# Message stage of a two-layer graph kernel: the product banks alternate, and half of a group's first products are issued before the previous group's last reading

## The chip, the cores and the metric

The kernel runs on one core of one Trainium2 chip. The metric is the device time of one execution in microseconds (us), taken as the median of several runs. Engines are named PE (TensorE matmul), PEld (its weight loads), DVE (VectorE), ACT (ScalarE), POOL (GpSimd) and SP (SyncE, which issues plain DMAs).

## The reference

There are 12,500 nodes with 32 features and 200,000 edges, sorted by destination. The first layer computes a message for each edge, with weights that are themselves made from the edge's 10 attributes, sums the messages per destination, adds them to x and takes a layer norm. The second layer is an attention layer over the same edges. Only the first layer's message stage is touched here. Per edge it is:

```python
y1, y2 = _sph(edge_vec)
h = 2.0 ** 0.5 * relu(emb @ W1 / 10.0 ** 0.5)          # 16 hidden values
w = (h @ W2 / 16.0 ** 0.5).reshape(E, 7, 16, 8)        # seven 16x8 weight blocks
s_out = PW_S * (einsum(xs, wa_s) + INV_SQRT3 * einsum(xv, y1, wb_s))
g_out = ...                                            # the same with wa_g, wb_g
v_out = PW_V * (... xs, y1, wc ... xv, wd ... xv, y2, we)
edge_ftr = concat([TANH_GAIN * tanh(s_out), gates * v_out]) * norm
return segment_sum(edge_ftr, edge_dst)
```

## The kernel before

Each of 125 partitions holds 1,600 consecutive edges. The message stage works on them in 40 chunks of 40 edges per partition; a chunk is ten groups, and a group is 4 x 125 = 500 edges, which lie along the free dimension on PE. That makes 400 groups. In the code `n` is the group's number over all, `k = n % 2` its parity, `gc` its place in the chunk (0 to 9). I call a group with k = 0 even and one with k = 1 odd. The outer loop's body is a turn of 20 groups, written out, and runs ten times (the first and last are unrolled with exceptions).

The work of one group, in the names used below:

- **Transposes** (line 777): PE turns the group's features (HL) so that edges lie along the free dimension, into PSUM; ACT copies them to FT[k] (line 698). They are made two groups ahead.
- **First products** (`round1`): four matmuls of 32 contraction rows each, q = 0 to 3, each on its own 32 rows of the array (line 782). Products 0 and 1 go to pair 0 of the product banks `G_ps`, products 2 and 3 to pair 1. Each product stands in the trace as two matmul records, so the four are "x8".
- **Second products** (`round2`): two more products, q = 0 and 1, again to pair 0, once it has been read.
- **Hidden** (line 802): one matmul on rows 64 to 95 for the next group's hidden values; ACT applies relu (line 702).
- **Multiplies 0, 1, 2** (line 900, DVE): each reads a pair (0, then 1, then 0 again), multiplies it with the hidden values and writes `prod`. `b_mul` counts them.
- **Reductions** (`sum_round`, line 811): PE sums `prod` of the previous two groups into R_ps; 16 matmul records are issued at the end of an even group and 8 at the end of an odd one.
- **Back** (line 822): PE transposes the result back in even groups; DVE then does lines 913, 916, 921 (even groups) and 926 (odd groups).
- DVE also does lines 886 and 890 in odd groups, for the features of a later group, and one scan (line 873 or 943, "fill" or "sums") in eight groups of ten. The groups at gc = 4 (even) and gc = 9 (odd) have no scan.
- POOL issues 8 gathers per two groups (line 640), up to ten pairs of groups ahead, held by `b_hi` (ACT's lines 691 and 692).

Every engine runs its own stream in the order in which it is written. PE's order for group n is: first products, back (even), transposes for n + 2, second products, hidden for n + 1, reductions. `round1(n)` waits until multiply 2 of group n - 1 is done (`b_mul` at 3n); `round2(n)` waits for multiply 0 of group n. DVE's order in a group is: multiply 0, multiply 1, line 926 (odd), multiply 2, then 886, scan, 890 (odd) or 913, 916, 921, scan (even).

Of the kernel before, what the change touches and what calls it, by code (L numbers as in the profile page):

```python
# [5 lines left out]
def gnn_resnorm_kernel(nc, x, src, dst, emb, vec, weight, W1, W2, attn, out):  # L6
# [19 lines left out]
    GW = GT * P  # L26
    GC = C // GT
    G2 = 2 * GC
# [65 lines left out]
    with ctx:  # L94
# [3 lines left out]
        def sem(name):  # L98
            return ctx.enter_context(nc.semaphore(name))
# [46 lines left out]
        G_ps = [ctx.enter_context(nc.psum_tensor(f"G_ps{i}", [128, 1024], f32)) for i in range(2)]  # L146
# [11 lines left out]
        def S(name):  # L158
            if name not in all_sems:
                all_sems[name] = sem(name)  # L160
            return all_sems[name]
# [4 lines left out]
        with ExitStack() as st:  # L166
# [310 lines left out]
            def first_tensor(pe):  # L477
                pe.wait_ge(S("a_id"), 2)
                pe.wait_ge(S("a_ones"), 1)
                pe.wait_ge(S("a_diag"), 1)  # L480
                for a in range(2):
                    last = nc.tensor.matmul(G_ps[0][0:P, a * 512:a * 512 + NSB // 2], ones[0:P, 0:P], blkbuf[0:P, a * NSB // 2:(a + 1) * NSB // 2], start=True, stop=True)
                last.then_inc(S("a_hrow"), 1)
                pe.wait_ge(S("a_diag"), 2)
                nc.tensor.matmul(R_ps[0:P, 0:P], ones[0:P, 0:P], diag[:, :], start=True, stop=True).then_inc(S("a_hrow"), 1)
                pe.wait_ge(S("a_w2x"), 9)
                for o in range(NR * MO):
                    last = nc.tensor.transpose(G_ps[0][:, o * HID:(o + 1) * HID], w2x[:, o * 128:(o + 1) * 128], ident[0:HID, 0:HID])
                last.then_inc(S("a_wt"), 1)
                pe.wait_ge(S("a_link"), 1)  # L490
                nc.tensor.transpose(Y_ps[0:P, 0:P], link[:, :], ident[0:P, 0:P]).then_inc(S("a_linkT"), 1)
                pe.wait_ge(S("a_sel"), 2)
                for a in range(2):
                    for b in range(4):
                        last = nc.tensor.transpose(T_ps[a][0:SELB, b * P:(b + 1) * P], (psel, ksel)[a][:, b * SELB:(b + 1) * SELB], ident[0:P, 0:P])
                    last.then_inc(S("a_selp"), 1)
# [4 lines left out]
        with ExitStack() as st:  # L501
# [52 lines left out]
            def some(n):  # L554
                return not isinstance(n, int) or n > 0
# [4 lines left out]
            with nc.Block() as block:  # L560
# [204 lines left out]
                @block.tensor  # L765
                def _(pe):
                    first_tensor(pe)
                    Tn = nc.tensor

                    def transposes(n, g, p):  # L770
                        if g % 2 == 0:
                            pe.wait_ge(S("b_hi"), p * 3 + 3)
                        if some(n):
                            pe.wait_ge(S("b_FT"), n)
                        for c in range(GT):
                            col0 = (c * 2 + g % 2) * HW
                            last = Tn.transpose(T_ps[0][:, c * P:(c + 1) * P], HL[g // 2 % 2][:, col0:col0 + HW], ident[0:P, 0:P])  # L777
                        last.then_inc(S("b_T"), 1)

                    def product(k, r, q, pair, a):  # L780
                        rows = slice(q * KF, (q + 1) * KF)
                        return Tn.matmul(G_ps[pair][:, a * 512:a * 512 + GW], wst[rows, r * 128:(r + 1) * 128], FT[k][rows, :], start=True, stop=True)  # L782

                    def round1(n, k):
                        pe.wait_ge(S("b_FT"), n + 1)
                        if some(n):
                            pe.wait_ge(S("b_mul"), n * 3)
                        product(k, 0, 0, 0, 0)
                        product(k, 0, 1, 0, 1)
                        product(k, 0, 2, 1, 1)  # L790
                        product(k, 0, 3, 1, 0).then_inc(S("b_G"), 1)

                    def round2(n, k):
                        pe.wait_ge(S("b_mul"), n * 3 + 1)
                        product(k, 1, 0, 0, 0)
                        product(k, 1, 1, 0, 1).then_inc(S("b_G2"), 1)

                    def hidden(n, k):
                        pe.wait_ge(S("b_FT"), n + 1)
                        if some(n):  # L800
                            pe.wait_ge(S("b_hid"), n)
                        Tn.matmul(T_ps[1][:, 0:GW], wst[2 * KF:3 * KF, 128:256], FT[k][2 * KF:3 * KF, :], start=True, stop=True).then_inc(S("b_H"), 1)  # L802

                    def sum_round(m, b, u):
                        if u == 0:
                            pe.wait_ge(S("b_mul"), m * 6 + 6)
                            if some(m):
                                pe.wait_ge(S("b_rt"), m)
                        for q in range(4):
                            pair, a = ((0, 0), (1, 0), (2, 0), (0, 1), (2, 1), (1, 1))[q % 2 * 3 + u]  # L810
                            last = Tn.matmul(R_ps[32 * q:32 * q + 32, 0:GW], red[:, u * KF:(u + 1) * KF],  # L811
                                             prod[b * 2 + q // 2][pair][:, a * GW:(a + 1) * GW], start=(u == 0), stop=(u == 2))
                        if u == 2:
                            last.then_inc(S("b_R"), 1)

                    def back(m):
                        pe.wait_ge(S("b_rt"), m + 1)
                        if some(m):
                            pe.wait_ge(S("b_yr"), m)
                        pe.sem_inc(S("go"), 1)  # L820
                        for c in range(GT):
                            last = Tn.transpose(Y_ps[0:P, c * 128:(c + 1) * 128], rt[:, c * P:(c + 1) * P], ident[:, :])
                        last.then_inc(S("b_Y"), 1)

                    def turn(t, first=False, last=False):
                        for g in range(G2):
                            n, k = t * G2 + g, g % 2
                            g2, p2 = (g + 2) % G2, t * RING + (g + 2) // 2
                            m, b = t * RING + g // 2 - 1, (g // 2 - 1) % 2
                            sums_due = not (first and g < 2)  # L830
                            round1(n, k)
                            if k == 0 and not (first and g < 4):
                                back(m - 1)
                            if not (last and g >= G2 - 2):
                                transposes(n + 2, g2, p2)
                            round2(n, k)
                            if not (last and g == G2 - 1):
                                hidden(n + 1, 1 - k)
                            if sums_due:
                                for u in ((0, 1), (2,))[k]:  # L840
                                    sum_round(m, b, u)

                    transposes(0, 0, 0)
                    hidden(0, 0)
                    transposes(1, 1, 0)
                    turn(0, first=True)
                    with pe.Fori(1, PAIRS - 1) as t:
                        turn(t)
                    turn(PAIRS - 1, last=True)
                    back(NPIECES - 2)  # L850
                    for u in range(3):
                        sum_round(NPIECES - 1, 1, u)
                    back(NPIECES - 1)

                @block.vector
                def _(dve):
# [36 lines left out]
                    def multiply(n, k, b, i):  # L893
                        if i == 0:
                            dve.wait_ge(S("b_hid"), n + 1)
                            dve.wait_ge(S("b_G"), n + 1)
                        if i == 2:
                            dve.wait_ge(S("b_G2"), n + 1)
                        gv = G_ps[(0, 1, 0)[i]][:, :].rearrange("p (a e) -> p a e", a=2)[:, :, 0:GW]
                        V.tensor_tensor(prod[b][i][:, :].rearrange("p (a e) -> p a e", a=2), gv,  # L900
                                        hid[k][:, :].rearrange("p (a e) -> p a e", a=1).broadcast_to([128, 2, GW]), ALU.mult).then_inc(S("b_mul"), 1)

# [693 lines left out]
```

## Time and profile before

| what | us |
|---|---|
| median of three runs | 4437.76 (4434.99 to 4440.44) |
| the profiled execution's own time | 4443.45 |
| its span | 4441.7 |
| DVE busy in the span | 3024.5 |
| PE busy in the span | 3333.9 |
| first and last `G_ps` product of the message stage | 371.3 and 2522.8 |

The profile is of one execution. Busy time of matmuls includes their overlap with one another, so it isn't the time in which a faster PE could do them. A wait in the tables is idle time of an engine, put down to the instruction that ended it.

### The profile page before, as it was taken

What the parts mean: (1) busy time and instruction counts of PE and PEld (TensorE: products, weight loads), DVE (VectorE), ACT (ScalarE), POOL (GpSimd) and SP (SyncE); (2) the same over time, 40 slices, a digit from 0 to 9 for tenths busy, and PEclk for the clock granted to TensorE, in tenths of its full rate; (3) what the DMA queues carried; (4) which work ended last, traced back from release to release, by engine and by line L of the source; (5) the groups of instructions that cost most, each with busy time, mean ns of one, the idle gap of its engine ahead of it and who ended that gap; (6) DMA issues with size and microseconds to landing.
All of it is one profiled execution on the core that took longest, in us unless ns stands there. A gap on an engine that the chain in (4) does not pass through costs nothing. (4 is left out here: it accounts for less than half of the span.)

```text
span 4441.7 us, 66461 instructions
## 1 busy us (share of the span) xinstructions
PE 3333.9 (75%) x20487; PEld 2105.1 (47%) x20487; DVE 3024.5 (68%) x4871; ACT 2187.2 (49%) x4787; POOL 3235.5 (73%) x3260
## 2 busy tenths in 40 slices
PE   0005888888888888888888604999999999999940
PEld 0002333333333333323323203999999999999940
DVE  5525999999999999999999733344444544444432
ACT  3004555555555555555555311466666666666620
POOL 5777777777777777777774077777777777777756
PEclk9999999999999999999999856999999999999975
DMA  9311222222222222222222102133333333333311
GB/s 325 90 49 34 49 48 48 55 50 47 48 48 48 48 50 53 48 47 48 48 47 43 34 12 68 42 72 73 72 73 72 73 72 73 72 73 72 73 29 27
DMA packets 269592, 272.69 MB, mean 61 GB/s; under 512 B 182593, under 2 KB 237673, under 8 KB 266803
## 3 DMA queue, kind: packets, MB, share of 16 engines
q1 hardware_dynamic: 164150, 207.75, 17.0%
q0 software_dynamic: 104928, 60.74, 9.6%
q10 hardware_dynamic: 462, 3.60, 0.3%
q8 instruction: 21, 0.34, 0.0%
q14 instruction: 31, 0.25, 0.0%
HBM read 181.82 MB, written 90.02 MB: 61 GB/s over the span
## 5 line engine op out<-in xcount | busy, mean ns | idle before, releaser
L640 POOL DMA_INDIRECT edge<-xp_d,idx x1440 | 1447.3, 1005 | 439.1 <-issue 425.1
L900 DVE TENSOR_TENSOR prod<-G_ps,hid 128x1000 f32<-128x1000 f32 x1200 | 1400.4, 1195 | 125.8 <-PE G_ps L782 113.1
L1297 POOL DMA_INDIRECT x1e<-tab_d,idxb x1122 | 1105.4, 985 | 342.7 <-issue 336.4
L782 PE MATMUL G_ps<-FT,wst 32*128 32x500 f32 x4800 | 896.3, 633 | 356.8 <-DVE prod L900 350.0
L1346 PE MATMUL G_ps<-tb,hot 128*126 128x442 f32 (+1 forms) x3968 | 799.1, 358 | 0.9 <-DVE x1e L1371 0.8
L1346 PEld LDWEIGHTS G_ps<-tb,hot 128*126 128x126 f32 x3968 | 742.7, 187 | 38.4 <-DVE x1e L1371 2.0
L782 PEld LDWEIGHTS G_ps<-FT,wst 32*128 32x128 f32 x4800 | 246.3, 184 | 792.2 <-DVE prod L900 724.6
L811 PE MATMUL R_ps<-prod,red 128*32 128x500 f32 x4800 | 589.7, 594 | 0.0
L702 ACT ACTIVATE hid<-T_ps 128x500 f32<-128x500 f32 x400 | 233.8, 585 | 677.4 <-PE T_ps L802 677.1
L1346 PE MATMUL T_ps<-tb,hot 128*126 128x442 f32 x2000 | 416.4, 360 | 186.3 <-DVE one_d L1430 186.3
L1346 PEld LDWEIGHTS T_ps<-tb,hot 128*126 128x126 f32 x2000 | 376.6, 188 | 205.0 <-issue 186.4
L802 PE MATMUL T_ps<-FT,wst 32*128 32x500 f32 x800 | 431.4, 618 | 3.0 <-ACT FT L698 3.0
L1371 DVE TENSOR_REDUCE x1e<-G_ps 125x17 f32<-125x442 f32 x496 | 269.6, 598 | 196.0 <-PE G_ps L1346 189.1
L1317 ACT ACTIVATE sqb<-x1e,sqb 125x32 f32<-125x32 f32 x1560 | 338.0, 347 | 0.0
L1346 PE MATMUL R_ps<-tb,hot 128*126 128x442 f32 x840 | 312.5, 372 | 21.6 <-DVE x1e L1371 21.5
L811 PEld LDWEIGHTS R_ps<-prod,red 128*32 128x32 f32 x4800 | 115.5, 109 | 413.2 <-issue 265.6
L777 PE MATMUL T_ps<-ident,HL 125*128 125x125 f32 x1600 | 249.8, 278 | 72.1 <-ACT HL L692 72.1
L1346 PE MATMUL Y_ps<-tb,hot 128*126 128x416 f32 x840 | 301.1, 358 | 0.0
L777 PEld LDWEIGHTS T_ps<-ident,HL 125*128 125x128 f32 x1600 | 177.1, 142 | 225.1 <-issue 150.3
L1062 ACT ACTIVATE ab<-edge,niot 128x1375 f32<-128x1375 f32 (+2 forms) x172 | 246.1, 1457 | 74.4 <-PE Y_ps L1346 36.2
L1312 ACT ACTIVATE sqb<-ex 125x40 f32<-125x40 f32 x40 | 9.6, 240 | 532.5 <-DVE one_d L1403 532.5
L1066 ACT ACTIVATE hot<-ab,ones 128x1375 fp32r<-128x1375 f32 (+2 forms) x172 | 244.3, 1445 | 0.0
(240 smaller groups left out, 4290.1 us busy)
## 6 DMA issues: line engine op xcount, KB each, us to landing
xd_d<-zeros SPq DMA_DIRECT2D x16, 1562.5 KB, 29.2
y_d<-ng SPq DMA_DIRECT2D x40, 595.0 KB
edge<-xp_d,idx POOLq DMA_INDIRECT x1440
xv<-xd_d SPq DMA_DIRECT2D x40, 560.0 KB
y_d<-zr SPq DMA_DIRECT2D x40, 560.0 KB
x1e<-tab_d,idxb POOLq DMA_INDIRECT x1122
edge<-sel_d SPq DMA_DIRECT2D x20, 750.0 KB
edge<-sel_d SPq DMA_DIRECT2D x20, 687.5 KB
```

The costliest lines, as they stand in the source:

```text
L640: nc.gpsimd.indirect_dma_start(out=edge_c[:, i, 8:8 + DIM], out_offset=None, in_=xp_d, in_offset=bass.IndirectOffsetOnAxis(col, 0)).then_i ...
L777: last = Tn.transpose(T_ps[0][:, c * P:(c + 1) * P], HL[g // 2 % 2][:, col0:col0 + HW], ident[0:P, 0:P])
L782: return Tn.matmul(G_ps[pair][:, a * 512:a * 512 + GW], wst[rows, r * 128:(r + 1) * 128], FT[k][rows, :], start=True, stop=True)
L802: Tn.matmul(T_ps[1][:, 0:GW], wst[2 * KF:3 * KF, 128:256], FT[k][2 * KF:3 * KF, :], start=True, stop=True).then_inc(S("b_H"), 1)
L811: last = Tn.matmul(R_ps[32 * q:32 * q + 32, 0:GW], red[:, u * KF:(u + 1) * KF], prod[b * 2 + q // 2][pair][:, a * GW:(a + 1) * GW], start= ...
L900: V.tensor_tensor(prod[b][i][:, :].rearrange("p (a e) -> p a e", a=2), gv, hid[k][:, :].rearrange("p (a e) -> p a e", a=1).broadcast_to([1 ...
L1062: nc.scalar.activation(ab[g % 2][:, 0:w], nodek[b][:, 0:w] if g == NG4 - 1 else nodes[b][:, 0:w], ACT.Abs, bias=niot[:, g:g + 1]).then_inc ...
L1066: nc.scalar.activation(hot[b][:, g * XPM:g * XPM + w], ab[g % 2][:, 0:w], ACT.Relu, bias=ones[:, 0:1], scale=-1.0).then_inc(S("d_hot"), 1)
L1297: nc.gpsimd.indirect_dma_start(out=gx[b][:, c * T1:(c + 1) * T1], out_offset=None, in_=tab_d, in_offset=bass.IndirectOffsetOnAxis(idx[b][: ...
L1317: last = nc.scalar.activation(wxv[:, 1 + c, 0:DIM], gx[h][0:P, c * T1:c * T1 + DIM], ACT.Copy, scale=wx[:, DIM * C1 + 1 + c:DIM * C1 + 2 + c])
L1346: last = nc.tensor.matmul(ps[0:PE2, 0:w], hot[b][:, g * XPM + j * P:g * XPM + j * P + PE2], tb[l][:, g * GS + f0 * KL:g * GS + f0 * KL + w ...
L1371: V.tensor_reduce(gx[b][0:P, c * T1 + f0:c * T1 + f1], ps[0:P, 0:(f1 - f0) * KL].rearrange("p (f k) -> p f k", k=KL), AX.X, ALU.max).then_ ...
```

## The change

The pairs swap with the parity of the group: in group n multiply 0 and 2 read pair k, multiply 1 reads pair 1 - k. The first products are cut in two. `round1a` (products 0 and 1, to pair k) is issued at the end of the previous group, after its reductions, and waits for that group's multiply 1; `round1b` (products 2 and 3, to pair 1 - k) stands where `round1` stood and waits for the previous group's multiply 2. Each half signals `b_G` for itself, and DVE has a wait more, before multiply 1. The first `round1a` stands ahead of the first turn.

```diff
-                    def round1(n, k):
+                    def round1a(n, k):
                         pe.wait_ge(S("b_FT"), n + 1)
                         if some(n):
+                            pe.wait_ge(S("b_mul"), n * 3 - 1)
+                        product(k, 0, 0, k, 0)
+                        product(k, 0, 1, k, 1).then_inc(S("b_G"), 1)
+
+                    def round1b(n, k):
+                        if some(n):
                             pe.wait_ge(S("b_mul"), n * 3)
-                        product(k, 0, 0, 0, 0)
-                        product(k, 0, 1, 0, 1)
-                        product(k, 0, 2, 1, 1)
-                        product(k, 0, 3, 1, 0).then_inc(S("b_G"), 1)
+                        product(k, 0, 2, 1 - k, 1)
+                        product(k, 0, 3, 1 - k, 0).then_inc(S("b_G"), 1)
 
                     def round2(n, k):
                         pe.wait_ge(S("b_mul"), n * 3 + 1)
-                        product(k, 1, 0, 0, 0)
-                        product(k, 1, 1, 0, 1).then_inc(S("b_G2"), 1)
+                        product(k, 1, 0, k, 0)
+                        product(k, 1, 1, k, 1).then_inc(S("b_G2"), 1)
...
-                            round1(n, k)
+                            round1b(n, k)
...
                             if sums_due:
                                 for u in ((0, 1), (2,))[k]:
                                     sum_round(m, b, u)
+                            if not (last and g == G2 - 1):
+                                round1a(n + 1, 1 - k)
 
                     transposes(0, 0, 0)
                     hidden(0, 0)
                     transposes(1, 1, 0)
+                    round1a(0, 0)
...
                         if i == 0:
                             dve.wait_ge(S("b_hid"), n + 1)
-                            dve.wait_ge(S("b_G"), n + 1)
+                            dve.wait_ge(S("b_G"), n * 2 + 1)
+                        if i == 1:
+                            dve.wait_ge(S("b_G"), n * 2 + 2)
                         if i == 2:
                             dve.wait_ge(S("b_G2"), n + 1)
-                        gv = G_ps[(0, 1, 0)[i]][:, :].rearrange("p (a e) -> p a e", a=2)[:, :, 0:GW]
+                        gv = G_ps[(k, 1 - k, k)[i]][:, :].rearrange("p (a e) -> p a e", a=2)[:, :, 0:GW]
```

## Rows read from the trace of the kernel before

**Rows 1.** Busy time of each engine before, in and after the message stage.
```profile
core 0: us, PE busy (x) PEld busy (x) DVE busy (x) ACT busy (x) POOL busy (x), PEclk, DMA share, GB/s
444.00:2540.00 2096.00, 1742.66 (x12422) 633.22 (x12422) 1979.11 (x2757) 1130.45 (x2491) 1501.91 (x1495) 1.00 0.23 47
```
**Rows 2.** Waits of DVE from 350 to 2545 us: total, times, longest.
```profile
DVE prod L900 <- PE G_ps L782: 113.1, 248, 8.0
```
**Rows 3.** One chunk, ten groups: busy time, then DVE's waits in it.
```profile
1210.50:1264.20 53.70, 44.81 (x324) 16.30 (x320) 51.02 (x71) 29.35 (x65) 41.20 (x42) 1.00 0.24 49
DVE prod L900 <- PE G_ps L782: 2.4, 6, 1.0
```
**Rows 4.** Timeline, an even group with a scan and the odd one's start: start, us, line.
```profile
1216.35 3.60 DVE L900 TENSOR_TENSOR prod<-G_ps,hid 128x1000 f32<-128x1000 f32 x3
1217.60 0.69 PE L782 MATMUL G_ps<-FT,wst 32*128 32x500 f32 x2 [0.62 <-DVE prod L900]
1218.71 1.88 PE L811 MATMUL R_ps<-prod,red 128*32 128x500 f32 x16
1220.52 1.12 PE L782 MATMUL G_ps<-FT,wst 32*128 32x500 f32 x8
1221.58 0.65 PE L777 MATMUL T_ps<-ident,HL 125*128 125x125 f32 x4
1221.78 2.31 DVE L900 TENSOR_TENSOR prod<-G_ps,hid 128x1000 f32<-128x1000 f32 x2 [0.28 <-PE G_ps L782]
1223.04 0.69 PE L782 MATMUL G_ps<-FT,wst 32*128 32x500 f32 x2 [0.81 <-DVE prod L900]
```
**Rows 5.** Timeline, start of the odd group after the even one without a scan.
```profile
1210.99 2.31 DVE L900 TENSOR_TENSOR prod<-G_ps,hid 128x1000 f32<-128x1000 f32 x2 [1.03 <-PE G_ps L782]
```
**Rows 6.** Timeline, an odd group without a scan and the even one's start.
```profile
1233.84 0.69 PE L782 MATMUL G_ps<-FT,wst 32*128 32x500 f32 x2 [0.82 <-DVE prod L900]
1233.95 0.65 PE L802 MATMUL T_ps<-FT,wst 32*128 32x500 f32 x1
1234.37 0.58 PE L782 MATMUL G_ps<-FT,wst 32*128 32x500 f32 x2
1234.96 1.05 PE L811 MATMUL R_ps<-prod,red 128*32 128x500 f32 x8
1235.14 1.20 DVE L900 TENSOR_TENSOR prod<-G_ps,hid 128x1000 f32<-128x1000 f32 x1
1236.40 1.12 PE L782 MATMUL G_ps<-FT,wst 32*128 32x500 f32 x8 [0.40 <-issue]
1236.84 0.59 DVE L890 TENSOR_REDUCE edge<-tmp 125x128 f32<-125x384 f32 x1
1237.45 0.70 PE L822 MATMUL Y_ps<-ident,rt 128*125 128x128 f32 x4
1237.66 2.31 DVE L900 TENSOR_TENSOR prod<-G_ps,hid 128x1000 f32<-128x1000 f32 x2 [0.22 <-PE G_ps L782]
1237.99 0.59 PE L777 MATMUL T_ps<-ident,HL 125*128 125x125 f32 x4
1238.91 0.69 PE L782 MATMUL G_ps<-FT,wst 32*128 32x500 f32 x2 [0.33 <-DVE prod L900]
```
**Rows 7.** The same wait: first of 36 with 0.22 us, last, and one near the end.
```profile
485.64 1.20 DVE L900 TENSOR_TENSOR prod<-G_ps,hid 128x1000 f32<-128x1000 f32 x1 [0.22 <-PE G_ps L782]
2365.66 1.20 DVE L900 TENSOR_TENSOR prod<-G_ps,hid 128x1000 f32<-128x1000 f32 x1 [0.22 <-PE G_ps L782]
2515.62 1.20 DVE L900 TENSOR_TENSOR prod<-G_ps,hid 128x1000 f32<-128x1000 f32 x1 [0.65 <-PE G_ps L782]
```
**Rows 8.** POOL's gathers of line 640: ns min/median/max, first and last start.
```profile
L640 POOL DMA_INDIRECT edge<-xp_d,idx x1440: 942/947/1517, 515.4 to 2400.5; - x180
```
**Rows 9.** Stage start: an odd group's first products, and the clock meanwhile (PEclk).
```profile
377.00:379.40 2.40, 2.16 (x9) 0.72 (x10) 0.84 (x2) 0.03 (x1) 1.79 (x3) 0.56 0.09 12
377.24 2.05 PE L782 MATMUL G_ps<-FT,wst 32*128 32x500 f32 x8 [1.32 <-DVE prod L900]
379.40 2.31 DVE L900 TENSOR_TENSOR prod<-G_ps,hid 128x1000 f32<-128x1000 f32 x2 [1.56 <-PE G_ps L782]
```

## What I predict, and how it is worked out

> **What bounds the kernel now.** I began with busy time by stage. In the message stage DVE is busy 1979 of 2096 us, 94%, and PE 1743, 83% [rows 1]. So the most that any reordering can give back is what DVE idles, and the table of DVE's waits says what that is: 113.1 us in 248 waits, all at line 900 and all for the product banks [rows 2]. The next view is one chunk, since the stage is 40 equal ones: 53.70 us, DVE busy 51.02, and six waits of 2.4 us in all [rows 3]. The question is where the six stand, and for that I read the timeline group by group.
>
> Five of the six stand at the start of an odd group. With a scan in the even group before it DVE idles 0.28 us [rows 4], without one 1.03 us [rows 5]: 4 x 0.28 + 1.03 = 2.15. The sixth, 0.22 us, stands at the start of the even group behind the odd group without a scan [rows 6]; the other even groups start without a wait [rows 4]. 2.15 + 0.22 = 2.37, the 2.4 of the table.
>
> What holds the odd group's start is a chain on PE, not the product banks. Multiply 0 of the even group starts at 1216.35 and releases the second products at 1217.60; these and hidden take until 1218.71, sixteen reductions until 1220.52, the four first products until 1221.64, and DVE starts 0.14 us later, at 1221.78 [rows 4]. PE does not idle between 1217.60 and 1221.64. Multiply 2, for whose bank the first products formally wait, ended at 1216.35 + 3.60 = 1219.95, over half a microsecond before PE got there. So from the even start to the odd start it is 5.43 us of PE, whatever the banks do. From the odd start to the even start, DVE's own work decides, except in the one case in five.
>
> **First part: products 0 and 1 earlier, at the start of an odd group (200 times).** In PE's stream they stay directly behind the reductions, and products 2 and 3 follow at once, because the multiply that these wait for is over. What matters is whether two products are done sooner than four. The four share the time: on four separate strips of rows they take 1.12 us [rows 4]. The second products are two, with hidden as a third, and the last record of them ends at 1234.37 + 0.58 = 1234.95, that is 1.11 us from the start at 1233.84 [rows 6]. So the time is that of two passes on one strip of rows, and two products cost what four cost. I take 0 us gained; the bounds are below.
>
> **Second part: the same at the start of an even group (200 times).** Here PE does idle today, 0.40 us, between the eight reductions and the first products, which wait for multiply 2 [rows 6]. The reductions start at 1234.96. In the even group the first products follow 1220.52 - 1218.71 = 1.81 us after sixteen, and sixteen last 1.88; so behind eight, which last 1.05, they can start at 1234.96 + 1.05 - 0.07 = 1235.94 instead of 1236.40, that is 0.46 us sooner. Products 0 and 1 are then done at 1237.06 and DVE may start at 1237.20. DVE is itself busy until 1236.84 + 0.59 = 1237.43 [rows 6], so the whole wait of 0.22 us goes and what is late next is DVE's own line 890. With a scan DVE was late already and nothing changes.
>
> Products 2 and 3 still wait for multiply 2 and start at 1236.40, beside the second pass of 0 and 1. That they run beside one another although a semaphore stands between is the assumption of this part; it rests on hidden, which has waits of its own in front of it and still starts 0.11 us after the second products and before their second pass (1233.95 against 1233.84 and 1234.37) [rows 6]. They end where they end today, so back and the transposes don't move (1237.45, 1237.99). PE idled 0.33 us before the second products of that group [rows 6]; with multiply 0 earlier by 0.22 this leaves 0.11, so the gain isn't caught there. Then the fixed 5.43 us begin 0.22 us earlier, and the whole chunk is 0.22 us shorter.
>
> There are 36 such waits of 0.22 us in the stage, from 485.64 to 2365.66 [rows 7]: 7.9 us. Ten more even starts, in the first and last turns where DVE has less to do, wait 0.30 to 0.65 us, 4.0 us in all (the largest two are like the last of [rows 7]). Products 0 and 1 can come up to 0.46 us sooner, so I take 3.4 of these. [...] Sum: 7.9 + 3.4 + 0.2 = 11.5 us.
>
> **Third part: waits and signals.** DVE gets one more wait, before multiply 1. Queued behind it are multiply 1, 2 and the rest of the group. Multiply 0 covers it with 1.20 us, and products 2 and 3 are done within about 0.1 us of multiply 0's start or before. Waits that are already met cost nothing in the rows: multiply 1, without a wait, starts 1.11 us after a multiply that lasts 1.20, and in [rows 4] the multiply 0 at 1216.35 carries two waits and shows no idle time before it. PE gets one more wait per group; in odd groups products 2, 3 and the transposes may slip by some 0.1 us, as hidden does behind the second products, and the 0.81 us that PE idles before the next second products cover that [rows 4]. One signal more is sent per group. Bounds of all this at an odd start: from nothing to the whole 0.14 us between the products' end and DVE's start, which is the only signalling delay that the rows show there. I take 0, because the second products and hidden also signal twice within 0.1 us.
>
> [...]
>
> **POOL** is the engine that could take the gain back. It issues 1440 gathers from 515.4 to 2400.5 [rows 8], 1.31 us each, 10.48 us for the eight of a pair of groups, against 53.70 / 5 = 10.74 for the pair. The pair becomes 10.70. POOL stays ahead, and it ends 120 us before the stage does. ACT's work is unchanged. The other stages aren't touched.
>
> Sum: 4443.45 - 11.5 = 4432.0 for a profiled execution like the one shown. That execution was 5.7 us above the median of 4437.76, so for the median 4437.76 - 11.5 = 4426.3.
>
> **The rivals.** *Half the products take half the time.* Then products 0 and 1 would be done 0.5 us earlier at odd starts as well: of the waits there, 0.28 vanishes four times and 1.03 becomes 0.53, 1.62 us per chunk, 65 us in all, and the time 4361. For it speaks that most of DVE's idle time stands just there; against it, the 1.11 us of the second products, which would have to be 0.6.
>
> *The two halves don't overlap.* If PE finished products 0 and 1 before it began 2 and 3, each group would cost PE another 1.05 us (the distance from the first products to what follows, 1236.40 to 1237.45 [rows 6]). PE's steps for a pair of groups, as distances between starts, are 1.05 + 0.54 + 0.59 + 1.11 + 1.81 in the even group and 1.06 + 0.65 + 1.12 + 0.98 in the odd, 8.9 us; plus 2.1 makes 11.0, more than today's 10.74. PE becomes the bound, 0.26 us per pair, 52 us in all: about 4490. Hidden's records speak against it.
>
> *The second signal delays the first.* The place is the odd start, 200 times, where nothing hides PE. If DVE starts d later there, because two signals now come where one did, the change is worth 11.5 - 200d. From d = 0.06 us it is slower than before; at the bound of 0.14 it is 16 us slower, 4454. For it speaks that this chain has no slack at all; against it, that the signal of products 0 and 1 comes first. A d of about 0.03 to 0.06, or an even start that is held by something that I don't see, gives no change: 4432 to 4438.
>
> **How the numbers follow.** My forecast, 4426 with a spread of 4421 to 4432, gets 0.68. No change to speak of (4432 to 4438) gets 0.11, slower through the signal (4438 to 4454) 0.09, the halves one after the other 0.05, half the time for half the products 0.07. The range of 4417 to 4445 takes in the forecast, the case of no change and the nearer half of the signal's, about 0.83. What a measurement of this kernel tells from no change is 0.2%, 8.9 us. The forecast is 11.5 us, close to that line: I give it 0.66 to be over it, 0.45, and with the fast rival 0.52. Slower by over 0.2% are the serial case and the upper part of the signal's, 0.12 with something for what I overlook. The rest, 0.36, is within.
>
> **What the profile of the changed kernel would show.** Right: 53.5 us per chunk; no wait at even starts; at odd starts still 0.28 and 1.03 us, put down to line 782; DVE's waits for the product banks down from 113 to about 101 us; products 0 and 1 of an even group start some 0.46 us before 2 and 3, and those of an odd group within 0.1 us of them; PE's second products still follow multiply 0 at once. Wrong in part: an odd start that waits 0.33 us or more (the signal), or under 0.1 (half the time). Wrong in whole: records of line 782 for products 2 and 3 that start only where those of 0 and 1 end, with back and transposes later by as much and PE without idle time before the second products.

## The result and the profile after

The changed kernel takes 4403.1 us (4402.2 to 4405.3, 4 runs) against 4439.1 us (4434.99 to 4441.09, 4 runs): a ratio of 0.9919, 95% interval 0.9903 to 0.9934, 36 us less. I had forecast 11.5 us less, 4426, and a range that began at 4417. The direction was right; the gain was three times what I had put down, and outside the range.

First DVE's waits from 350 to 2545 us, then one chunk and its waits, as in [rows 2] and [rows 3]. The columns of the chunk are the same: stretch, its length, then busy time and count for PE, PEld, DVE, ACT and POOL, the granted clock, the DMA share and GB/s. The lines behind the products have moved: the multiplies are at L909 now, the reductions at L815, back at L826.

```profile
DVE prod L909 <- PE G_ps L782: 82.0, 204, 8.0
1208.00:1260.92 52.92, 46.71 (x324) 17.74 (x320) 50.97 (x71) 29.33 (x66) 40.41 (x42) 1.00 0.24 49
DVE prod L909 <- PE G_ps L782: 1.6, 5, 0.9
```

DVE's waits for the product banks are down from 113 to 82 us, and a chunk has five in place of six. DVE's busy time per chunk has not changed (51.0 us), so what went is idle time: 53.71 us per chunk before, 52.93 after (means of 34 chunks). From the first multiply to the last it was 2151.3 us, now 2117.3, that is 34.0 us. The two profiled executions differ by 41.0 us; the other 7 lie in later stages. Over the fifteen kernels of this study (one profiled execution each) the time from the last multiply to the end scatters between 1906 and 1917 us, though nothing of it was edited in any of them, so I don't count these 7 us to the change.

Now the timeline around an odd group. The fence shows the start of an even group with a scan, PE's chain to the odd group's start, and the odd group's end, to be laid beside [rows 4] and [rows 6].

```profile
1202.84 3.60 DVE L909 TENSOR_TENSOR prod<-G_ps,hid 128x1000 f32<-128x1000 f32 x3
1204.08 0.69 PE L782 MATMUL G_ps<-FT,wst 32*128 32x500 f32 x2 [0.64 <-DVE prod L909]
1205.19 1.88 PE L815 MATMUL R_ps<-prod,red 128*32 128x500 f32 x16
1207.01 1.12 PE L782 MATMUL G_ps<-FT,wst 32*128 32x500 f32 x8
1208.16 2.31 DVE L909 TENSOR_TENSOR prod<-G_ps,hid 128x1000 f32<-128x1000 f32 x2 [0.17 <-PE G_ps L782]
1211.50 0.30 PEld L782 LDWEIGHTS G_ps<-FT,wst 32*128 32x128 f32 x4 [0.82 <-issue]
1211.51 1.57 PE L782 MATMUL G_ps<-FT,wst 32*128 32x500 f32 x8
1211.96 0.30 PEld L782 LDWEIGHTS G_ps<-FT,wst 32*128 32x128 f32 x4 [0.16 <-DVE prod L909]
1213.00 0.70 PE L826 MATMUL Y_ps<-ident,rt 128*125 128x128 f32 x4
```

The last four rows are the early half as I had described it. The weights of products 0 and 1 are loaded at 1211.50, those of 2 and 3 at 1211.96, 0.46 us later, and back follows 1.04 us behind the second half. The halves overlap. PE's chain to the odd start is also what it was: from 1204.08 to the first products at 1207.01 it takes 2.93 us against 2.92 in [rows 4].

What I had not expected is in the fifth row, DVE's start at 1208.16. From the first products (1207.01) to DVE's start (1208.16) it is 1.15 us. In [rows 4] it is 1.26 (1220.52 to 1221.78). With or without a scan this holds: the odd start without one waits 0.92 us in place of 1.03 [rows 5]. PE's records of the four products look the same, 1.12 us each time. Over all odd starts inside the loop it is 1.155 against 1.258 us, 0.10 less each time. The ends of matmul records are modelled, so equal records don't prove that the matmuls are as fast as before; what is sure is that DVE starts sooner after them. Which part of this lies with PE and which with DVE is what the experiments had to find.

### The profile page after: what moved, and what is told of

It reads as the page before. It is cut to its first block and busy times, and to the rows that moved or that the text cites. A ratio compares the mean times of both kernels' runs of the same rounds, so it can differ in the third digit from the quotient of the medians.

```text
span 4400.7 us, 66821 instructions
## 1 busy us (share of the span) xinstructions
PE 3407.2 (77%) x20487; PEld 2157.3 (49%) x20487; DVE 3018.4 (69%) x4871; ACT 2183.4 (50%) x4787; POOL 3205.2 (73%) x3260
## 5 line engine op out<-in xcount | busy, mean ns | idle before, releaser
L640 POOL DMA_INDIRECT edge<-xp_d,idx x1440 | 1419.5, 986 | 439.1 <-issue 426.6
L909 DVE TENSOR_TENSOR prod<-G_ps,hid 128x1000 f32<-128x1000 f32 x1200 | 1399.4, 1194 | 94.9 <-PE G_ps L782 82.0
L782 PE MATMUL G_ps<-FT,wst 32*128 32x500 f32 x4800 | 988.8, 633 | 244.3 <-DVE prod L909 241.6
L782 PEld LDWEIGHTS G_ps<-FT,wst 32*128 32x128 f32 x4800 | 303.6, 183 | 701.3 <-DVE prod L909 518.8
L815 PE MATMUL R_ps<-prod,red 128*32 128x500 f32 x4800 | 587.2, 592 | 0.0
L815 PEld LDWEIGHTS R_ps<-prod,red 128*32 128x32 f32 x4800 | 115.2, 109 | 411.8 <-issue 265.4
```

Source lines behind the costliest of these rows:

```text
L640: nc.gpsimd.indirect_dma_start(out=edge_c[:, i, 8:8 + DIM], out_offset=None, in_=xp_d, in_offset=bass.IndirectOffsetOnAxis(col, 0)).then_i ...
```

## The experiments

All but the last three concern these 0.10 us. Each ratio is to the kernel before, run alongside. Throughout, D is the time from the start of the first products to DVE's start, at starts where DVE waits; it is the figure to watch.

**Split signal alone.**

```diff
-                        product(k, 0, 1, 0, 1)
+                        product(k, 0, 1, 0, 1).then_inc(S("b_G"), 1)
...
-                            dve.wait_ge(S("b_G"), n + 1)
+                            dve.wait_ge(S("b_G"), n * 2 + 1)
+                        if i == 1:
+                            dve.wait_ge(S("b_G"), n * 2 + 2)
```

> The kernel before with one edit: the first products stay together, in their old place and banks, but product 1 sends a signal of its own, and DVE's multiply 0 waits for that one; multiply 1 waits for the second signal, of product 3. Theory A (the four products end one behind the other, so the second of them is known about 0.11 us before the fourth): odd starts wait 0.17 and 0.92 us in place of 0.28 and 1.03, the even start without a scan 0.11 in place of 0.22, the chunk goes from 53.72 to 53.06 us, and the time falls by 40 x 0.66 = 26 us to about 4412. Rival B (the four end together, and the 0.11 us come from the swapped banks or from the halves being separate instructions behind separate waits): nothing changes, 4439.

Measured: 4410.1 us, ratio 0.9934 (0.9921 to 0.9948), chunk 53.10 us, D = 1.15 to 1.16. This one edit to the kernel before, without swapped banks and without anything issued earlier, brings most of the gain. Rival B fell.

```profile
1210.74 1.12 PE L782 MATMUL G_ps<-FT,wst 32*128 32x500 f32 x8
1211.89 2.31 DVE L902 TENSOR_TENSOR prod<-G_ps,hid 128x1000 f32<-128x1000 f32 x2 [0.17 <-PE G_ps L782]
```

**The changed kernel with a joint wait.**

```diff
-                            dve.wait_ge(S("b_G"), n * 2 + 1)
-                        if i == 1:
-                            dve.wait_ge(S("b_G"), n * 2 + 2)
+                            dve.wait_ge(S("b_G"), n * 2 + 2)
```

> The changed kernel with one edit: DVE's multiply 0 waits for both halves of the first products instead of the first half. Swapped banks and the early issue of products 0 and 1 stay. Theory A: the whole gain is in the earlier signal, so all waits come back (odd 0.28 and 1.03, even 0.22 us), chunk 53.7, time 4439. Rival B (it is the early issue and the swapped banks that shorten PE's chain): the waits stay at 0.17 and 0.92 us and the time near 4410.

Measured: 4425.4 us, ratio 0.9969 (0.9957 to 0.9980), chunk 53.39, D = 1.21. Neither theory had that. Waiting for the last of the four did not bring back 1.26.

**The signal on the third product.**

```diff
-                        product(k, 0, 1, 0, 1)
                         product(k, 0, 2, 1, 1)
+                        product(k, 0, 1, 0, 1).then_inc(S("b_G"), 1)
```

with DVE's waits as in the first run.

> Like the split signal in the kernel before, but the products are issued in the order 0, 2, 1, 3, so that the signal for pair 0 hangs on the third product and not on the second. Theory A with equal steps of about 0.055 us from product to product: half of the gain at each start, odd starts wait about 0.22 and 0.97 us, chunk 53.4, time about 4426. Variant A2 (only the last product is late, by 0.11 us): as the split signal, about 4412. Rival B: 4439.

Measured: 4418.2 us, ratio 0.9949 (0.9936 to 0.9963), chunk 53.20, D = 1.17. One place later costs 0.02 us, not 0.055. The products do end one behind the other, but steps of 0.02 explain 0.04 of the 0.10 us only. Theory A was incomplete.

**Two signals, DVE waits for the later; banks alone.** The first has the two `then_inc` of the split signal and `dve.wait_ge(S("b_G"), n * 2 + 2)` before multiply 0. The second has the pairs of `product` and `gv` from the change (k and 1 - k) and nothing else.

> The kernel before with two signals (after product 1 and after product 3) as in the split-signal run, but DVE's multiply 0 waits for the later one. Banks and places are the old ones. In the kernel before DVE starts 1.26 us after the first products do at an odd start, with the joint wait in the changed kernel 1.22. If sending a signal after product 1 is what makes the last signal 0.04 us earlier (theory S), this kernel shows 1.22 us and runs at about 4428. If it was the swapped banks or the halves behind separate waits (theory W), it shows 1.26 us and runs at 4439.

> The kernel before with the pairs of banks swapped by parity and nothing else: one signal, all four first products in the old place. If the swapped banks give the 0.04 us (theory W, its first half), 1.22 us from the first products to DVE's start and about 4428; if they are without effect, which both theory S and theory A hold, 1.26 us and 4439.

Measured: 4429.7 us, 0.9981 (0.9972 to 0.9990), D = 1.21 to 1.22, and 4438.7 us, 0.9999 (0.9990 to 1.0008), D = 1.26. The swapped banks by themselves are without effect. Something that comes with the second signal is worth 0.05 us, which I could not explain.

**A fifth product behind the fourth**, to see whether the last product is late only because the array changes form behind it.

```diff
                         product(k, 0, 3, 1, 0).then_inc(S("b_G"), 1)
+                        product(k, 0, 3, 1, 0).then_inc(S("b_G"), 1)
```

> Split signals in the kernel before, with product 3 made twice: DVE's multiply 0 waits for product 3 the first time, multiply 1 for the second time. The extra product costs PE about 1 us per group, so the time will be higher; only the distance from the first products to DVE's start counts. Theory L (a signal is late where the array changes its form right behind the product, because that waits until it is drained): the fourth product is no longer the last of its form and its signal comes with 1.17 to 1.20 us. Theory P (the place in the row of four decides): 1.22 to 1.26 us as before.

A single execution, 4452 us: D = 1.19 in most places. That seemed to speak for theory L. It did not: the first and last turn, treated below, told otherwise.

**A signal that nobody waits for; four signals.** The first gives product 1 a `then_inc` on the otherwise unwatched `go`. The second gives each of the four products one on `b_G`, and DVE waits for 4n + 4.

> The kernel before with a signal after product 1 that goes to a semaphore nobody waits on; DVE waits for product 3's as ever. With two signals on the semaphore that DVE watches, and DVE waiting for the later, the distance from the first products to DVE's start was 1.21 to 1.22 us in place of 1.26, unexplained so far. Theory S1 (it is on PE's side: the last product of four reports sooner if an earlier one reports as well): 1.21 us here too, chunk 53.46, 4429. Theory S2 (it is on DVE's side: an earlier change of the semaphore that it watches makes it answer sooner): 1.26 us, 4439.

> The kernel before with a signal after each of the four first products, on one semaphore, and DVE waiting for the fourth. [...] If more signals make the last one earlier (theory S carried on: 0.05 us for the first extra one), 1.15 to 1.21 us and 4415 to 4430.

Measured: 4446.8 us, 1.0015 (1.0006 to 1.0024), D = 1.28 to 1.29; and 4441.2 us, 1.0006 (0.9997 to 1.0016), D = 1.27. With a signal more ahead the later one came later (D of 1.28 against 1.26 us), so theory S1 fell; S2 had its 1.26 and 4439 wrong as well. The second run, 1.27 us and 4441, showed nothing of the gain that theory S carried on puts at 1.15 to 1.21 us and 4415 to 4430. What settled it was to read D separately in the first and last turn of the stage, which are written out with constants, and in the loop. (The stage is 20 turns of 20 groups, 18 of them in the loop. I wrote ten turns above, which is wrong.) In the kernel before both read 1.26. With four signals they differ: 1.27 us in the loop (1210.11 to 1211.38), 1.34 in the last turn (2457.81 to 2459.15).

Two waits stand in the source before multiply 0, for `b_hid` and for `b_G`. The trace shows what DVE's queue (DVEq) is given for the first of the two instructions that they become. The first line is of the kernel before, the other two of the changed kernel; x400 is how often it comes, behind it stand ns (least, median, most) and the first and last start:

```profile
L896 DVEq EVENT_SEMAPHORE  x400: 21/21/21, 373.4 to 2521.0; - x134
L903 DVEq FUSED_REGOPS  x360: 46/46/60, 482.4 to 2381.9; - x180
L903 DVEq EVENT_SEMAPHORE  x40: 21/21/21, 373.2 to 2486.8; - x40
```

**The form of the wait alone.**

```diff
-                        product(k, 0, 3, 1, 0).then_inc(S("b_G"), 1)
+                        product(k, 0, 3, 1, 0).then_inc(S("b_G"), 2)
...
-                            dve.wait_ge(S("b_G"), n + 1)
+                            dve.wait_ge(S("b_G"), n * 2 + 2)
```

> The kernel before with one signal per group as ever, but product 3 raises b_G by 2 and DVE waits for 2n + 2. [...] Theory F (an instruction with two waits starts 0.065 us later after the last signal than one with a single wait; this is what the split signal got for nothing): from the first products to DVE's start 1.19 us in the loop and 1.26 us in the two outer turns, 0.39 us less per chunk, time 4439 - 14 = 4425. Rival P (place and number of the signals do it all): 1.26 us everywhere, 4439.

Measured: 4421.3 us against 4435.6 run alongside, ratio 0.9969 (0.9956 to 0.9981), chunk 53.29. The first two rows are from the loop, the last two from the last turn:

```profile
1213.74 1.12 PE L782 MATMUL G_ps<-FT,wst 32*128 32x500 f32 x8
1214.93 2.31 DVE L900 TENSOR_TENSOR prod<-G_ps,hid 128x1000 f32<-128x1000 f32 x2 [0.20 <-PE G_ps L782]
...
2450.65 1.12 PE L782 MATMUL G_ps<-FT,wst 32*128 32x500 f32 x8
2451.91 2.31 DVE L900 TENSOR_TENSOR prod<-G_ps,hid 128x1000 f32<-128x1000 f32 x2 [0.26 <-PE G_ps L782]
```

1.19 and 1.26 us in one kernel, with the same signal on the same product. The 360 groups of the loop have the wait for `b_G` on the multiply here, the 40 others ahead of it. Theory F held in each number. Its wording, an instruction with two waits, did not: each instruction has one, and what counts is which of them has the late one.

**The same taken out of the changed kernel.** With `b_hid` counted in twos the wait for `b_G` stands ahead of the multiply in all 400 groups again.

```diff
-  ... ACT.Relu, scale=HSCALE).then_inc(S("b_hid"), 1)
+  ... ACT.Relu, scale=HSCALE).then_inc(S("b_hid"), 2)
...
-                            pe.wait_ge(S("b_hid"), n)
+                            pe.wait_ge(S("b_hid"), n * 2)
...
-                            dve.wait_ge(S("b_hid"), n + 1)
+                            dve.wait_ge(S("b_hid"), n * 2 + 1)
```

> [...] Early half, swapped banks and split signal stay. Theory F: 1.22 us from the first products to DVE's start everywhere (1.15 to 1.16 in the changed kernel's loop), 0.065 us more at five or six starts per chunk, chunk 53.25 us, time 4403 + 12 to 14 = about 4416. What then remains to the kernel before, 1.22 against 1.26 us, is the place of the signal alone. Rival P: 1.15 us and 4403.

Measured: 4414.1 us, ratio to the kernel before 0.9952 (0.9939 to 0.9966), chunk 53.32, D = 1.22 to 1.23 in the loop and outside. Rival P fell, and theory F had 1.22, a chunk of 53.25 and 4416.

```profile
1209.50 1.12 PE L782 MATMUL G_ps<-FT,wst 32*128 32x500 f32 x8
1210.72 2.31 DVE L909 TENSOR_TENSOR prod<-G_ps,hid 128x1000 f32<-128x1000 f32 x2 [0.25 <-PE G_ps L782]
```

All of them together, with D in us:

| kernel | signal that DVE waits for, of those sent | it comes at | wait for `b_G` in the loop | D in the loop | D in the two outer turns | chunk |
|---|---|---|---|---|---|---|
| before; banks alone | 4th product, only one | 1.165 | ahead | 1.26 | 1.26 | 53.71 |
| form of the wait | 4th, only one | 1.165 | on the multiply | 1.19 | 1.26 | 53.29 |
| idle signal | 4th, one ahead | 1.191 | ahead | 1.28 | 1.28 | 53.88 |
| two signals, later | 4th, one ahead | 1.191 | on the multiply | 1.21 | 1.28 | 53.45 |
| changed, joint wait | 4th, one ahead | 1.191 | on the multiply | 1.21 | 1.28 | 53.39 |
| four signals | 4th, three ahead | 1.242 | on the multiply | 1.27 | 1.34 | 53.76 |
| third place | 3rd, none ahead | 1.148 | on the multiply | 1.17 | 1.24 | 53.20 |
| split signal | 2nd, none ahead | 1.132 | on the multiply | 1.16 | 1.22 | 53.10 |
| changed, waits merged | 2nd, none ahead | 1.132 | ahead | 1.22 | 1.22 | 53.32 |
| changed | 2nd, none ahead | 1.132 | on the multiply | 1.16 | 1.22 | 52.93 |

The third column is the moment at which the trace has `b_G` change, in us from the start of the first products (the commonest value in the loop). It gives PE's part: 1.132, 1.148 and 1.165 us for the second, third and fourth product, 0.017 from one to the next, and 0.026 more for each signal sent ahead of the one waited for. DVE's part has two values: the multiply starts 0.023 us after the change where it carries the wait itself, and 0.093 us after it where the wait stands ahead. The 0.093 are 0.027 until the EVENT_SEMAPHORE starts and 0.066 from there to the multiply. The two parts add up to D in every row, in the loop and in the outer turns, where all have the wait ahead. One odd start of each kind (group 125), in us from the first products:

| kernel | `b_G` changes | EVENT_SEMAPHORE for it | multiply 0 |
|---|---|---|---|
| before | 1.165 | 1.192 | 1.258 |
| form of the wait | 1.165 | none | 1.188 |
| changed | 1.132 | none | 1.156 |
| changed, waits merged | 1.132 | 1.160 | 1.225 |

The fifth product fits as well: with product 3 signalled at 1.165, D is 1.19 in the loop and 1.26 in the outer turns, the figures of a fourth product, so theory L is refuted.

**The order of PE's work.** PE's chain to the odd start holds sixteen reductions [rows 4], which nothing there waits for. This variant of the changed kernel puts the odd group's first products between them.

```diff
-                                for u in ((0, 1), (2,))[k]:
-                                    sum_round(m, b, u)
+                                sum_round(m, b, (0, 2)[k])
...
                                 round1a(n + 1, 1 - k)
+                            if k == 0:
+                                round1b(n + 1, 1)
+                                if sums_due:
+                                    sum_round(m, b, 1)
```

> The changed kernel with PE's order in even groups altered: the first products of the odd group (both halves) are issued between the eight reductions of u = 0 and the eight of u = 1, not behind all sixteen; odd groups as in the changed kernel. Theory A says that the odd start is held by PE's chain from multiply 0 of the even group, of which 8 reductions are 0.84 us. With these behind the products the odd start comes from DVE's own work: waits at odd starts with a scan 0, without one about 0.1 us, chunk about 51.5 us against 52.9, time 4403 - 40 x 1.4 = about 4346. Rival C (PE pays for the extra changes between reductions and products, and the transposes and second products behind them become late): PE idles nowhere, DVE waits for the second products instead, and the time stays between 4370 and 4403. Rival D (POOL's gathers, 1.29 us each and 10.3 us for the eight of a pair, become the bound): chunk 51.5 to 52 us with DVE waiting for gathers late in the stage.

> The kernel before with the split signal and with the odd group's four first products between the two halves of the even group's reductions; banks are not swapped and no product is issued before its group is due otherwise. If the gain of the variant with the products between (4355) is in the order alone, this is within 0.2% of it, about 4358: what it lacks is the early half at the even start without a scan, 0.1 us per chunk or 4 us. If the swapped banks are needed there (products 0 and 1 must wait for multiply 2, which ends about 0.25 us after PE gets to them), PE's chain is late by that much and the time is 4365 to 4385.

> The variant with the first products between the reductions and the old banks (4348), without the split signal: one signal and one wait as in the kernel before, so that the order of PE's work in even groups is all that differs from it. Odd starts come from DVE's own work there, so the signal should matter only at the one even start in a chunk without a scan, which waited 0.40 us: about 0.5 us here, 0.1 x 40 = 4 us, 4352. If the split signal were worth its 29 us here too, 4375.

Measured, in that order: 4354.6 us, ratio 0.9805 (0.9792 to 0.9819); 4348.2 us, 0.9794 (0.9781 to 0.9808); 4358.0 us, 0.9815 (0.9802 to 0.9828). The chunks are 51.67, 51.51 and 51.66 us. I had expected 4346, 4358 and 4352. The second is the fastest kernel of the study, 90 us below the kernel before run alongside, with the old banks and no early half. In the first one, with the swapped banks and the early half, DVE waits 10 us in all for gathers, in 23 pieces. That is rival D's sign, at a small size; its waits for products are down to 21 us from 82 (36 in the second). So the swapped banks do take product waits away here, and the gathers take most of that back: from the first multiply to the last the two need 2064.0 and 2063.3 us:

```profile
DVE tmp L897 <- DMA edge<-xp_d,idx: 10.1, 23, 1.2
DVE prod L913 <- PE G_ps L782: 21.1, 48, 8.0
```

The timeline of the fastest, an even group's end and an odd start:

```profile
1185.56 1.12 PE L782 MATMUL G_ps<-FT,wst 32*128 32x500 f32 x8 [0.25 <-DVE prod L906]
1186.22 0.84 DVE L949 TENSOR_TENSOR_SCAN Z<-kpp,O 125x328 f32<-125x328 f32 x1
1186.61 1.05 PE L811 MATMUL R_ps<-prod,red 128*32 128x500 f32 x8
1186.97 2.29 DVE L906 TENSOR_TENSOR prod<-G_ps,hid 128x1000 f32<-128x1000 f32 x2
```

The first products now wait 0.25 us for multiply 2, are issued ahead of eight reductions, and DVE starts the odd group straight from its scan, without a wait. Of the odd starts only those without a scan still wait, 0.40 us. The split signal, all that the third kernel lacks of the second, is worth 5.9 us there (2069.2 against 2063.3).

## Why the prediction was wrong

**What bounds the kernel** was read rightly. The waits stood where I had put them, the chain to the odd start was PE's and not the banks', and the banks alone moved the time by nothing (0.9999).

**The step that failed** is the third part's 0 for the signal at the odd starts, and with it the first part's "I take 0 us gained". For the signal I gave bounds "from nothing to the whole 0.14 us", all on the side of a loss. The runs show a gain of 0.10 us at the 180 odd starts in the loop: 0.033 because product 1 reports two places ahead of product 3, and 0.070 because the wait for `b_G` moved from an instruction ahead of the multiply onto the multiply. In the outer turns there was the 0.033 alone. I had counted the added wait before multiply 1, found it covered, and not asked what the edit does to the wait it replaces. The row at 1216.35 that I leaned on ([rows 4], no idle time in spite of two waits, of which the multiply itself carries one) shows waits already met; it says nothing of a wait that ends last. From the first multiply to the last the steps measured are: kernel before 2151.3 us, form of the wait 2136.1, split signal 2127.7, changed kernel 2117.3. So the form is worth 15.2 us and the place 8.4, at all starts that wait, and my sum had put both at nothing for the odd ones. That two products cost what four cost is true of PE's records, and nearly of the signals (1.132 us for product 1, 1.165 for product 3); "0 us gained" does not follow from it. The range had no room for the gain because the rival that put one there, half the time for half the products, was priced at 65 us and refused with the 1.11 us of [rows 6]; nothing between 0 and 0.5 us per start had a case.

**The second part**, the even starts, was right in mechanism and nearly in size, but that its sum comes near is in part luck. The last step above, early issue and banks, is 10.4 us; I had 11.5. Of the 0.22 us at 36 even starts the signal alone had already taken 0.10, 3.7 us in all, so like for like I had 7.8. The step gave 6.4 us in the loop, more than the 4.3 us of waits that were left there, because multiply 0 now starts 0.05 us (mean of the 36) before the record of line 897 ahead of it ends; I had counted the gain only up to that end. The outer turns gave 4.0 where I had 3.6. No run shows the sum's 0.2 us for the first products of the first turn. What the runs show is that the first odd start there, which waited 1.56 us before [rows 9] and 1.54 with the split signal alone, has no wait in the changed kernel, and that the first turn, from its first multiply to the second turn's, takes 109.45 us there against 111.29 with the split signal alone and 112.15 before.

**The rivals.** The halves overlap, as hidden's records had said: they start 0.46 us apart and take 1.57 us together. The signal's rival had its sign wrong here, since the signal waited for is the first sent; yet its price is real. One signal ahead costs 0.026 us and three cost 0.077, and the idle signal made the kernel slower by 0.15% (0.06 to 0.24). That price falls on the signal that is sent later (1.191 us in place of 1.165), and in the changed kernel multiply 0 waits for the first, at 1.132 us.

**What I had listed to look for** came out so: even starts without a wait, yes in the loop; 0.46 us between the halves, yes; odd waits of 0.28 and 1.03, no, 0.17 and 0.92; waits down to 101 us, no, 82; 53.5 us per chunk, no, 52.93. I had called an odd wait under 0.1 the sign of the fast rival and had no reading for 0.17.

## What to carry to other kernels

Where a chain hands over from one engine to another hundreds of times with no slack, put the signal on the earliest matmul that the reader really needs (0.017 us per product here) and send none ahead of it (0.026 us for each here). See to it that the wait that ends last stands on the reader's own instruction (0.070 us here), and the waits that are met early on an instruction before. Before shortening a hand-over, look at what stands in the chain and need not: moving eight reductions behind the products was worth more than twice the whole change (81 us for the order alone against 36). And an edit that replaces a wait can change which instruction carries it, as it did here in 360 of 400 groups; the queue's rows in the trace show that before its cost is put at zero.

## What the runs showed of the hardware

- The four products on separate strips of rows, whose eight records together last the same 1.12 us in the kernel before and in the changed one, report one behind the other at 0.017 us per product (`b_G` changes at 1.132, 1.148, 1.165 us for the second, third and fourth).
- A signal sent ahead of the one waited for made it later by 0.026 us, whether DVE watched its semaphore or nobody did (1.165 to 1.191 us in both; three ahead made 1.242).
- A multiply 0 that carries the late wait itself started 0.023 us after the semaphore changed. Where an EVENT_SEMAPHORE ahead of it carries that wait, it started 0.093 us after (D 1.26 against 1.19 us with the same signal).
- The same line of source gave one form in the loop (360 groups) and the other in the turns with constants (40 groups) of one kernel.
